# Seven experts' second products from fp16 parts, with first products two experts ahead

**Profile.** One profiled execution on the slowest core, in us unless ns is written; L12 is line 12 of the kernel. 1 busy time (PEld: TensorE's weight loads), 2 busy tenths in 40 slices (PEclk: granted clock), 3 DMA queues, 4 the chain that ended last, 5 costly groups with the idle time before them and its releaser, 6 DMA issues.

```text
span 219.3 us, 5317 instructions
## 1 busy us (share of the span) xinstructions
PE 204.3 (93%) x2175; PEld 154.8 (71%) x2175; DVE 127.2 (58%) x237; ACT 145.7 (66%) x252; POOL 121.9 (56%) x96
## 2 busy tenths in 40 slices
PE   0799989999999999999999999999897899999994
PEld 0665547777877778787788779865776877777762
DVE  2588877556757475337696502530669766666502
ACT  2586889978979789756477776515656976665310
POOL 2048569999999999996816992341443011111110
PEclk9999999999999999999999999999999999999999
DMA  6899999999898798799439999964000049963001
GB/s 180 319 396 436 378 190 220 190 183 180 166 197 164 135 197 165 132 161 226 93 106 385 338 217 184 368 242 190 1 3 0 3 161 341 345 201 113 3 0 48
DMA packets 68208, 41.44 MB, mean 189 GB/s; under 512 B 54604, under 2 KB 64532, under 8 KB 67860
## 3 DMA queue, kind: packets, MB, share of 16 engines
q1 hardware_dynamic: 68184, 41.10, 74.0%
HBM read 27.21 MB, written 0.26 MB: 125 GB/s over the span
## 4 chain that ended last, share of the span: by engine, by line
PE 79%; DVE 6%; ACT 4%; issue 3%; POOL 3%; DMA 2%; SPq 2%; POOLq 0%; ACTq 0%
PE ps L601 18%; PE ps L565 16%; PE ps L739 13%; PE ps L712 6%; PE ps L506 5%; PE ps L651 5%; PE ps L666 4%; DMA region_x<-region_c 2%; SPq L342 2%; PE ps L619 2%; PE ps L630 2%; PE ps L586 1%; PE ps L659 1%; PE ps L750 1%; POOL region L423 1%
## 5 line engine op out<-in xcount | busy, mean ns | idle before, releaser
L1194 DVE TENSOR_REDUCE nmax<-ps 128x1 f32<-128x1024 f32 x32 | 39.1, 1223 | 25.8 <-PE ps L565 25.8
L565 PE MATMUL ps<-region_x,region_q 128*128 128x512 f16 x192 | 46.6, 379 | 1.5 <-ACT region_p L907 1.0
L601 PE MATMUL ps<-region_t,region_c 128*128 128x128 f16 x768 | 47.6, 219 | 0.0
L601 PEld LDWEIGHTS ps<-region_t,region_c 128*128 128x128 f16 x768 | 45.3, 98 | 3.0
L907 ACT ACTIVATE region_p<-ps,nbias 128x1024 f32<-128x1024 f32 x32 | 35.9, 1120 | 14.5 <-DVE nbias L1196 14.4
L423 POOL TENSOR_TENSOR region<-region_p,region 128x1024 f16<-128x1024 f32 x19 | 40.4, 2134 | 5.2 <-ACT region L892 4.7
L565 PEld LDWEIGHTS ps<-region_x,region_q 128*128 128x128 f16 x192 | 17.2, 98 | 19.1 <-issue 2.4
L1043 DVE TENSOR_TENSOR region_t<-ps,region_t 128x512 f16<-128x512 f32 x34 | 22.1, 686 | 7.3 <-ACT region_t L851 4.7
L496 POOL TENSOR_TENSOR region_t<-region_t 68x256 f16<-68x256 f32 x7 | 4.7, 671 | 38.5 <-ACT region_t L983 38.5
L892 ACT CAST region<-region_p 128x1024 f16<-128x1024 f32 x18 | 18.8, 1046 | 0.5
L851 ACT CAST region_t<-ps 128x512 f16<-128x512 f32 x26 | 13.9, 588 | 6.9 <-PE ps L506 6.8
(11 more groups left out here) (180 smaller groups left out, 368.8 us busy)
## 6 DMA issues: line engine op xcount, KB each, us to landing
region<-in_L_ffn_w_dram SPq DMA_DIRECT2D x4, 1024.0 KB, 7.8
region_k<-in_L_ffn_w_dram SPq DMA_DIRECT2D x4, 1024.0 KB, 9.3
region_q<-in_L_ffn_w_dram SPq DMA_DIRECT2D x4, 1024.0 KB, 11.1
region_c<-in_L_ffn_w_dram SPq DMA_DIRECT2D x4, 1024.0 KB, 7.7
ctx_in<-in_ctx_dram SPq DMA_DIRECT2D x4, 512.0 KB, 7.4
region_k<-in_L_attn_v_dram SPq DMA_DIRECT2D x1, 2048.0 KB, 15.8
region<-in_L_attn_k_dram SPq DMA_DIRECT2D x1, 2048.0 KB, 18.7
region_a<-in_L_xattn_Wq_dram SPq DMA_DIRECT2D x2, 512.0 KB, 5.6
```

The lines of the kernel that those rows point to most:

```text
L565: mm = pe.matmul(score_ps(g)[:, half * BANK:(half + 1) * BANK], qt[:, qw, b, 2 * t:2 * t + 2, :], ctxT[:, b % 2, cw, half * BANK:(half + 1 ...
L601: mm = pe.matmul(bank(1, PV)[:, q * P:(q + 1) * P], ctx_sb[:, b, cw, c], pT[:, g % TURNED, pw, c, :], start=(c == 0 and cw + pw == 0), sto ...
L1194: dve.tensor_reduce(nmax[:, g:g + 1], score_ps(g), AX.X, ALU.max, negate=True).then_inc(nmax_ok, 1)
```

**Timings so far.**

| what | value |
|---|---|
| median of 3 runs | 222.56 us (221.85 to 223.18) |
| profiled execution: its time | 221.07 us |
| profiled execution: span | 219.3 us |
| granted TensorE clock, mean | 1.0 |
| TensorE matmul busy | 204.3 us (93%) |
| VectorE busy | 127.2 us (58%) |
| ScalarE busy | 145.7 us (66%) |
| GpSimd busy | 121.9 us (56%) |
| TensorE share of the chain that ended last | 79% |

**Computes.**

```python
scores_t = swapaxes(softmax(x @ router_w.T), 1, 2)
gate_vals, sel_idx = top_k(scores_t, 17)
tokens = x[b_idx, sel_idx]                                # x: normalised
h = einsum('becd,edh->bech', tokens, w1) + b1             # 256 -> 1024
h = gelu(h)
y = einsum('bech,ehd->becd', h, w2) + b2                  # 1024 -> 256
out = zeros_like(x).at[b_idx, sel_idx].add(y * gate_vals[..., None])
```

**Change tried.**

- For experts 0 to 6 the second weights (times 256) and the hidden values are split into fp16 parts, and the second product becomes three fp16 matmuls for each of the eight chunks. ScalarE and VectorE split the second weights, those of experts 0 to 3 ahead of the loop; GpSimd splits the hidden values. Expert 7 keeps fp32 matmuls.
- The second bias is a matmul of 40 rows (high parts, zeros, low parts) that opens each accumulation, prepared by GpSimd, in place of a broadcast load, a scaling on ScalarE and an addition on VectorE.
- The result's high part is made by ScalarE and its low part by VectorE, both straight from PSUM with the gate value as the scale.
- First products run two experts ahead. There are four buffers of split first weights in place of three, and loads and splits move to other places.
- 20 transposes of the identity at the start of TensorE's program, and 8 more ahead of the first gather, are added.

```diff
-        rings = [region_0, region_k, region_c, region_q]
+        rings = [region_0, region_k, region_q, region_c]
         w1_sb = [r[:, 0:2048].rearrange("p (c n) -> p c n", c=DC) for r in rings]
-        w2_sb = [r[:, 2048:4096].rearrange("p (m d) -> p m d", m=HC) for r in rings]
+        ring_w2 = [r[:, 2048:4096] for r in rings]
+        ctx_flat = ctx_in32[:, :, :, :].rearrange("p b c d -> p (b c d)")
+        w2_raw = ring_w2 + [ring_w2[2], ring_w2[3], ctx_flat, ring_w2[2]]
+        w2_split = [halves(r) for r in (ctx_flat, ring_w2[0], region_p[:, 0:2048], ring_w2[1], region_v[:, 2048:4096],
+                                        ring_w2[0], region_p[:, 0:2048])]
...
             def load_w2(e):
-                n = e % RING
-                if e >= RING:
-                    sp.wait_ge(y_ps, e - RING + 1)
-                sp.dma_start(w2_sb[n], w2[e].rearrange("(m p) d -> p m d", p=P)).then_inc(w2_in[n], 16)
+                if e in (RING, RING + 1):
+                    sp.wait_ge(w2_lo, 2 * (e - 1))
+                elif e == RING + 2:
+                    sp.wait_ge(y_ps, 1)
+                elif e == LAST:
+                    sp.wait_ge(w2_lo, 2 * (RING + 1))
+                sp.dma_start(w2_raw[e].rearrange("p (m d) -> p m d", m=HC), w2[e].rearrange("(m p) d -> p m d", p=P)).then_inc(w2_in[e], 16)
...
             expert(0)
             expert(1)
-            sp.wait_ge(turned, first_unit(TILES - 1) + 2)
-            sp.dma_start(b2_bc, b2.rearrange("(a e) d -> a e d", a=1).to_broadcast([AS, E, D])).then_inc(b2_in, 16)
+            expert(2)
             expert(3)
-            expert(2)
-            for e in range(RING, RING + 3):
-                load_w1(e)
-            load_w2(RING)
-            load_w1(RING + 3)
-            for e in range(RING + 1, E):
-                load_w2(e)
+            load_w1(4)
+            sp.wait_ge(b2_clear, 1)
+            for row in (0, 32):
+                sp.dma_start(b2_raw[row:row + E], b2).then_inc(b2_in, 16)
+            load_w1(5)
+            load_w1(6)
+            load_w2(4)
+            load_w2(5)
+            load_w1(7)
+            load_w2(6)
+            load_w2(7)
...
-            split_first(0)
+            split_first(0, [0])
             bank_power(0, 3)
+            split_first(0, [1])
+            pool.wait_ge(vp_ps, 2)
+            pool.memset(b2_raw, 0.0).then_inc(b2_clear, 1)
             split_first(1, [0])
             lo, hi = 1, 2
             pool.wait_ge(var_ok, 4)
             power()
             pool.wait_ge(normed, 2 * NJ)
             split_first(1, [1])
+            pool.wait_ge(b2_in, 32)
+            pool.wait_ge(attended, GROUPS)
+            link(pool.tensor_scalar(b2_raw, b2_raw, WSCALE, None, ALU.mult))
+            link(pool.tensor_copy(b2_split, b2_raw))
+            link(pool.tensor_tensor(b2_split[32:BROWS], b2_raw[32:BROWS], b2_split[32:BROWS], ALU.subtract))
+            pool.sem_inc(b2_ok, 1)
             bank_power(1, 5)
             lo, hi = 0, 1
             pool.wait_ge(var_ok, 6)
             pool.wait_ge(bank_ps, 4 * NJ)
             for other in range(NJ):
                 pool.memset(own[:, 1 - other, :, other * SLOTS:(other + 1) * SLOTS], 0.0).then_inc(cleared, 1)
+            def per_slot(cols):
+                return ident[0:BROWS, cols:cols + E].rearrange("p (e a) -> p e a", a=1).to_broadcast([BROWS, E, AS])
+            link(pool.tensor_tensor(b2_row, per_slot(0), per_slot(32), ALU.add))
+            pool.tensor_scalar(b2_row[:, LAST], b2_row[:, LAST], 1.0 / WSCALE, None, ALU.mult).then_inc(b2_ok, 1)
             tokens_lo(1)
-            for e in range(E - 1):
-                pool.wait_ge(y_hi, e + 1)
-                if e >= 2:
-                    pool.wait_ge(mixed, e - 1)
-                pool.tensor_tensor(y_split[:, e % 2, 1, :], y_sb[:, e % 2, :], y_split[:, e % 2, 0, :],
-                                   ALU.subtract).then_inc(y_lo, 1)
+            for e in range(LAST):
+                n = e % 3
+                if e >= 3:
+                    pool.wait_ge(y_ps, e - 2)
+                for half in range(2):
+                    ms = slice(4 * half, 4 * half + 4)
+                    pool.wait_ge(hid_ok, 2 * e + half + 1)
+                    link(pool.tensor_copy(h_split[:, 0, n, ms, :], h_act[:, e % 2, ms, :]))
+                    pool.tensor_tensor(h_split[:, 1, n, ms, :], h_act[:, e % 2, ms, :], h_split[:, 0, n, ms, :],
+                                       ALU.subtract).then_inc(h_lo, 1)
...
+            def keep_clock(n, dst):
+                for _ in range(n):
+                    pe.transpose(dst[:, 0:P], ident[:, :], ident[:, :])
             pe.wait_ge(consts, 1)
+            keep_clock(20, bank(1, 1))
...
             def expert_down(e):
-                pe.wait_ge(w2_in[e % RING], 16 * (e // RING + 1))
-                pe.wait_ge(hid_ok, 2 * (e + 1))
-                if e == E - 1:
-                    pe.wait_ge(hid_in, 2 * (E - 1))
+                pe.wait_ge(b2_ok, 2)
+                if e == LAST:
+                    pe.wait_ge(hid_in, 2 * LAST)
                 elif e:
-                    pe.wait_ge(y_ok, e)
-                for m in range(HC):
-                    mm = pe.matmul(result_ps(e), h_act[:, e % 2, m, :], w2_sb[e % RING][:, m, :],
-                                   start=(m == 0), stop=(m == HC - 1))
+                    pe.wait_ge(y_lo, e)
+                pe.matmul(result_ps(e), b2_row[:, e, :], b2_split, start=True, stop=False)
+                if e == LAST:
+                    pe.wait_ge(w2_in[e], 16)
+                    pe.wait_ge(hid_ok, 2 * E)
+                    raw = w2_raw[e].rearrange("p (m d) -> p m d", m=HC)
+                    for m in range(HC):
+                        mm = pe.matmul(result_ps(e), h_act[:, e % 2, m, :], raw[:, m, :], start=False, stop=(m == HC - 1))
+                else:
+                    pe.wait_ge(w2_lo, 2 * (e + 1))
+                    for m in range(HC):
+                        pe.wait_ge(h_lo, 2 * e + m // 4 + 1)
+                        for hw, ww in PARTS:
+                            mm = pe.matmul(result_ps(e), h_split[:, hw, e % 3, m, :], w2_split[e][:, ww, m * D:(m + 1) * D],
+                                           start=False, stop=(m == HC - 1 and hw == 1))
                 mm.then_inc(y_ps, 1)
...
+            keep_clock(8, bank(0, 0))
             gather(0)
             spread_prob(1)
             expert_up(0, slice(0, SLOTS))
             gather(1)
             slot_probs()
             expert_up(0, slice(SLOTS, AS))
-            turn_own(0)
             pe.wait_ge(slot_read, 1)
+            expert_up(1, slice(SLOTS, AS))
             for e in range(E):
-                if e + 1 < E:
-                    expert_up(e + 1, slice(SLOTS if e == 0 else 0, AS))
-                if e + 1 < E:
-                    turn_own(e + 1)
+                if e + 2 < E:
+                    expert_up(e + 2, slice(0, AS))
+                turn_own(e)
                 expert_down(e)
...
-            def first_hi(e):
+            def first_hi(e, cs=range(DC)):
                 act.wait_ge(w1_in[e % RING], 16 * (e // RING + 1))
-                if e >= 3:
-                    act.wait_ge(hid_ps, 2 * (e - 2))
+                if e >= RING:
+                    act.wait_ge(hid_ps, 2 * (e - RING + 1))
+                elif e == 3:
+                    act.wait_ge(bank_out, NJ)
                 elif e == 2:
-                    act.wait_ge(bank_out, NJ)
+                    act.wait_ge(wo_ps, NJ)
                 elif e == 1:
                     act.wait_ge(vp_ps, 2)
                 else:
                     act.wait_ge(scored, TILES)
-                for c in range(DC):
+                for c in cs:
                     if e < 2:
                         act.wait_ge(first_scaled, DC * e + c + 1)
-                    act.mul(w1_split[e % 3][:, 0, c], w1_sb[e % RING][:, c], 1.0 if e < 2 else WSCALE).then_inc(w1_hi, 1)
+                    act.mul(w1_split[e % RING][:, 0, c], w1_sb[e % RING][:, c], 1.0 if e < 2 else WSCALE).then_inc(w1_hi, 1)
+            def second_hi(e, pieces=range(2)):
+                act.wait_ge(w2_in[e], 16)
+                if e == 0:
+                    act.wait_ge(ctx_lo, B)
+                elif e == 1:
+                    act.wait_ge(w2_lo, 2)
+                elif e == 2:
+                    act.wait_ge(turned, first_unit(TILES - 1) + 2)
+                elif e == 3:
+                    act.wait_ge(w2_lo, 4)
+                elif e == RING:
+                    act.wait_ge(bank_out, NJ)
+                else:
+                    act.wait_ge(y_ps, e - RING + 1)
+                for n in pieces:
+                    cols = slice(1024 * n, 1024 * (n + 1))
+                    act.mul(w2_split[e][:, 0, cols], w2_raw[e][:, cols], WSCALE).then_inc(w2_hi, 1)
             first_hi(0)
+            second_hi(0)
             def result_hi(e):
-                act.wait_ge(y_ok, e + 1)
```

(145 more changed lines are left out.)

**Forecast.** TensorE bounded the kernel before; a closed ScalarE-VectorE round would then pace the loop. Expert 6 at about 213 us, not 207.47, less about 0.6 us: 5 us longer; early waits return 0.6 us: 227.0 us, range 219.0 to 230.0.

**Outcome.** Run time went up by 3.9%.

| kernel | median | ratio to the kernel before (95% interval) |
|---|---|---|
| before | 222.4 us | |
| changed | 231.62 us (229.36 to 232.19) | 1.0392 (1.035 to 1.0433) |

The change makes the kernel 9.2 us slower. The forecast was 227.0 us, 219.0 to 230.0 us. The two profiled executions lie further apart than the medians: 232.11 us against 221.07 us, 11.0 us.

The account below looks back on a forecast made before the run.

Parts of the forecast that it names:

- a gain of moved splits: Ahead of the loop: splits moved into the attention and bank stages mostly fill waits; shortened early waits give 0.6 us.
- a closed round between ScalarE and VectorE: Expert loop: bias addition, GELU, weight splits and result low half wait on each other, 5.6 us a turn, delaying TensorE.
- TensorE's gain: Second products of experts 0 to 6: 3.46 us falls to about 2.73 us, 0.73 us seven times, 5.1 us.
- The stated way to the other side: Expert loop: engines run far enough ahead that the round never closes, TensorE stays the limit, 216.3 us; faster 0.22.
- The 1.2 us of waiting: Ahead of the first second product: working two experts ahead fills about 1.2 us of TensorE's waiting.
- The rounds' sum: Expert loop: four turns of 5.6 us and one of 6.8 us put expert 6 at about 213 us, before 207.47 us.
- The start of the loop: Low half of result 0 at about 184 us of the span, from which the turns are counted.

**Why the prediction was wrong.**

The direction and the mechanism in the loop were right, the size was not: 9.2 us slower, 4.6 us forecast, and the time of 231.62 us fell outside the range of 219.0 to 230.0 us. In the two traces the difference is 10.9 us. Some 6.4 us of this are beyond the forecast: 3.0 us arose by the start of the loop, 1.5 us in its turns, 0.6 us is a gain of moved splits that did not come, and 1.3 us lies behind the low half of result 5.

**The main cause, a closed round between ScalarE and VectorE: right.** In each turn VectorE made the low half of a result, added the next expert's bias, waited for ScalarE's GELU, turned slots and high pieces of weights, made the low pieces, and only then came to the next result's low half, for which TensorE waited. In the changed kernel this took 5.66 us with two pieces of weights (forecast 5.6 us) and TensorE waited 7.8 us in the loop. That the two numbers agree is partly luck: the forecast counted nothing for GpSimd's work beside the low pieces, and with GpSimd's subtraction left out the same round took 5.16 us. With the round opened (the bias addition and the result ahead of VectorE's splits, GELU behind ScalarE's, the same work otherwise) TensorE's waits fell to 0.9 us, the seven second products came within 29.1 us instead of 38.8 us, and the kernel took 223.93 us instead of 231.62 us. So 7.7 of the 9.2 us hang on the order of instructions on two engines. The ratios to the kernel before, 1.035 to 1.0433 and 1.0021 to 1.0107, do not touch. Moving only the results ahead of the splits left the round at 5.5 us and the kernel at 237.1 us: an order that is a rotation of the same circle opens nothing.

**TensorE's gain: a term mis-sized.** The forecast had a second product fall from 3.46 to 2.73 us, 0.73 us each: 24 products at the pace of another stage (1.31 us for 12, so 2.62 us) and 0.11 us for a bias row. The products did come at that pace, one every 0.109 us, but the bias row took 0.23 us and the change from it to the products another 0.12 us: 2.97 us in all. So the saving is 0.49 us, 3.4 us for seven and not 5.1 us. With the round opened a turn is 5.0 us where about 4.7 us was forecast. From expert 0 to expert 6 it is then 29.1 us against 32.56 us before: 1.5 us of that is the first product moved ahead of the stretch, 2.9 us six times this saving, and 0.9 us goes to the waits that are left. The stated way to the other side, 216.3 us, was thus 1.7 us too low even with every wait gone from the loop, and the delay ahead of it comes on top. The 1.2 us of waiting that working two experts ahead should fill there were not filled: from the first gather (the product that collects the experts' tokens) to the first second product it was 11.08 us, 9.6 us without the moved first product, against 8.8 us before, with a wait of 0.62 us for GpSimd's subtraction at its end.

**The rounds' sum: right in form, 1.5 us short.** From the low half of result 0 to that of result 5 it was 30.7 us (starts at 186.97 and 217.66 us), forecast 29.2 us. The five turns took 6.87, 7.34, 5.66, 5.66 and 5.16 us, where 5.6, 6.8, 5.6, 5.6 and 5.6 us were forecast. The first of them, after TensorE's 3.5 us wait, had its second product at the granted clock of 0.50 (5.33 us, not 2.81 us). GpSimd's subtraction beside VectorE's splits made two low pieces 2.87 us instead of 2.36 us; with that subtraction left out the kernel took 229.6 us, 2.0 us less, though the intervals overlap.

**The start of the loop: the step that failed.** The forecast put the low half of result 0 at about 184 us and had the splits that were moved ahead of the loop fill waits for the most part, with 0.6 us given back. The low half started at 186.97 us, and nothing was given back. Three parts of this delay can be read; they add up to more than 3.0 us, since the 184 us was an estimate without terms, so their shares in it stay open. (1) TensorE reached the bank's scores at 125.33 us instead of 123.67 us, after a wait of 2.06 us for the turned second context at 40 us, which the kernel before does not have. (2) Five low pieces of weights stand on VectorE ahead of the mean square that releases the second GELU of the bank. Here are the last four, and that mean square, in the changed kernel's timeline, and then the mean square in that of the kernel before:

```profile
149.40 2.74 DVE L1133 SCALAR_TENSOR_TENSOR region_p<-region_q,region_p 128x1024 f16<-128x1024 f32 x2
152.06 2.82 DVE L1133 SCALAR_TENSOR_TENSOR wo_sb<-region_q,wo_sb 128x1024 f16<-128x1024 f32 x2
154.81 0.14 DVE L1221 TENSOR_REDUCE msq<-ssq 128x1 f32<-128x4 f32 x1
```
```profile
152.27 0.16 DVE L1124 TENSOR_REDUCE msq<-ssq 128x1 f32<-128x4 f32 x1 [6.38 <-ACT region_t L933]
```

VectorE had waited 6.38 us there, which looked like room for five pieces of 1.22 us; beside GpSimd they took 7.3 us, and the mean square came 2.5 us later, 0.9 us more than the delay that it had inherited. By the first gather the kernel was 2.5 us late in all (168.62 against 166.09 us). (3) In the first turn the low pieces stood beside GpSimd's work, and the three took 4.6 us where 3.65 us was counted. What makes the second context late is not settled. Without the 20 transposes at the start the wait was 0.85 us instead of 2.06 us and the kernel took 230.55 us, 1.1 us less, which is inside the spread of its runs. The transfer that it waits for took 4.63 us in that trace, 4.74 us before and 5.70 us in the changed kernel.

**The granted clock: not the main cause.** With 28 transposes in the 3.5 us wait, the product after it took 2.81 us, but the stretches at half clock came at other places and the kernel took 233.37 us. What decides is the kernel with the round opened: at the same mean granted clock of 0.985 it took 225.77 us in one execution, the changed kernel 232.11 us. Filling the gap in one place brought nothing; removing the gaps did.

**What to carry to other kernels.**

When two engines hand work to each other in fixed order, write down one turn of each as a circle and add up the durations along it: if the sum is above the turn of the engine that should set the pace, that engine waits, however idle the others look (here VectorE and ScalarE were busy for 64% and 68% of the span). To open such a circle, put the operation that the other engine needs next (here the bias addition) ahead of the bulk work that nobody needs this turn, and check that the new order is not the old circle begun at another point. What a neighbour costs depends on this too: GpSimd's subtraction lengthened the closed circle by 0.5 us a turn, and with the circle open the loop ran at TensorE's pace although the subtraction was still there. An idle stretch ahead of an operation on the critical path can hold less work than its length: here work of 6.1 us by its length alone took 7.3 us beside GpSimd, and a wait of 6.38 us did not hold it.

**What the runs showed of the hardware.**

- A VectorE split with both inputs in SBUF (128x1024) took 1.22 us alone and 1.72 us beside GpSimd's subtraction; that subtraction (128x272) took 0.70 us alone and mostly 1.6 us beside VectorE. With the round opened, and VectorE busy with splits back to back, one took 4.06 us. In the kernel with the round opened, GpSimd's timeline:

```profile
192.88 4.06 POOL L533 TENSOR_TENSOR region_t<-region_t 128x272 f16<-128x272 f32 x1
...
197.37 0.70 POOL L533 TENSOR_TENSOR region_t<-region_t 128x272 f16<-128x272 f32 x1
```

  The Trainium skill, page "SBUF — State Buffer", section "Who interferes with whom", says that a VectorE instruction with two SBUF inputs contends with a GpSimd instruction that reads SBUF, and that the pair of ports that they share is an exclusive lock. The traces agree: VectorE lost 0.50 us, no more than one subtraction of 0.70 us. GpSimd lost up to 3.4 us, more than one split: beside the subtraction of 4.06 us VectorE made three splits in a row at their usual pace (1.21 us, and 2.35 us for two).
- The granted clock fell to 0.50 after one wait of 3.5 us, and in another run after shorter ones (in the run with the 28 transposes, 0.63 and 0.51 from 158 to 162 us, after waits of 0.5 to 0.7 us). The changed kernel's trace has the same short waits there, at the full clock. Between executions of the kernel with the round opened, those with a mean granted clock of 1.0 took 222.55 and 223.03 us, two at 0.985 took 225.7 and 225.77 us.
- With 68 columns of weights an fp16 product of 256 columns came every 0.109 us, just as with 128. The 24 products behind the bias row (40 rows) took 2.74 us together, 0.12 us more than at that pace.
